# A factorization tower on one core: the first tile's shifted rows made with VectorE copies and TensorE transposes, and one block's gathers spread over five tiles

## The chip, the cores and the metric

The kernel runs on one core of a Trainium2 chip. The time is that of the device in microseconds (us) from one execution, and the median of several. The profile is of one execution; its times are us from the first instruction of the span.

## What is computed

From 32 tables (rows of 32 floats) one row each is gathered for each of 512 samples. The fields are crossed with each other in two layers, and a small dense tower follows:

```python
e = jnp.stack([tbl_0[ids[:, 0]], ..., tbl_31[ids[:, 31]]], axis=1)   # 512 x 32 fields x 32
x0 = prev = e
for W in (filter_0, filter_1):                                    # 32*32 x 128, 32*128 x 128
    z = jnp.einsum('bhd,bmd->bhmd', x0, prev).reshape(b, h * m, d)
    prev = jax.nn.relu(jnp.einsum('bpd,pn->bnd', z, W[0]))
    outs.append(prev)
z = jnp.sum(jnp.concatenate(outs, axis=1), axis=-1)               # 512 x 256
h = jnp.concatenate([z, dense_ctx], axis=1)
h = jnp.maximum(h @ W_top1 + b_top1, 0.0)
h = jnp.maximum(h @ W_top2 + b_top2, 0.0)
y = h @ W_top3
```

## The kernel before

**Tiles.** The 512 samples are four blocks of 128. A block has 32 coordinates, taken four at a time, so there are 32 tiles: eight to a block, each with 128 samples and 4 coordinates, 512 columns. Tiles run in pairs (`over_pairs`, L216): pair -1, in which only the preparation of tiles 0 and 1 takes place, pair 0, a loop over pairs 1 to 14, and pair 15. Each engine has its own queue and walks the same order, a tile being 16 steps.

**Rows.** GpSimd gathers with one indirect DMA for each field and block (L306), 32 to a block. At the start it issues all 32 of block 0, waits until they have landed and sets `s_rows` (L366); then come 26 of block 1 (`EARLY`, L367), and the other six spread over tile 0 (L370). Those of blocks 2 and 3 go into `next_rows`, four a tile over eight tiles.

**Layer 1 of a tile.** ScalarE writes `staged` from the rows (L409), four copies of the 32 fields for each coordinate. TensorE transposes it, one transpose for each of the four coordinates (L662), and ScalarE copies the result from PSUM to `x_rep` (L424): partition 32q + f holds field f. SP then makes `rolled` from `x_rep` with DMAs (`shift`, L275): for each j of four, four DMAs that write x_rep's rows from 4j + q on to partition group q (L283), and one for the fifth j (L288), 17 to a tile. VectorE multiplies `rolled[:, j]` with `x_rep` for each j (`product1`, L515), TensorE sums five matmuls of these products in the bank `acc1` (`layer1`, L671), each of which the trace shows as two matmuls. ScalarE writes relu of it (`cur1_hi`, L431), VectorE the rest that the shorter float format lost (`cur1_lo`, L521) and the running sum (L249). `s_sum1` tells that the bank may be written again, and the next tile's first layer 1 matmul waits for it.

**Layer 2 of a tile** (`mix`, L684 to L686). In each of 16 steps two banks, each from three matmuls (high by high, low by high, high by low part), 96 to a tile. VectorE scales and adds up the even steps straight from PSUM (L552), ScalarE scales the odd ones into `terms` (L451), which GpSimd adds to `acc_p` (L334) and folds at the tile's end (L340, L345).

**Order of the work around the change.** Layer 1 of a tile is prepared in the steps of the tile ahead of it, and for tiles 0 and 1 ahead of anything else. `stage` waits for `s_rows` and for the transposes of the tile ahead, as `staged` is one buffer; `copy_x` waits for all five products of the tile ahead, as `x_rep` is one buffer. TensorE's first instruction waits for the weights, the next for `staged`; layer 1 of tile 1 starts when `s_sum1` of tile 0 is set, and the bank matmuls of tile 0 follow it on TensorE's queue.

**Other preparation.** SP loads the weights; `dense` and `w_dense` come with three DMAs each, after VectorE has zeroed the buffers. VectorE makes the low parts of the second layer's weights (L497).

Of the kernel before, what the change touches and what calls it, by code (L numbers as in the profile page):

```python
# [33 lines left out]
ALU = mybir.AluOpType  # L34
# [3 lines left out]
P = 128  # L38
B, F, D = 512, 32, 32
N1 = N2 = 128  # L40
DENSE = 16
H1, H2 = 512, 256
Q = P // F
# [11 lines left out]
PER_STEP = HG * ED  # L55
UNITS = G * PER_STEP
J = 5
EARLY = 26
GATHER_TILES = 8
K1T = 3  # L60


# [35 lines left out]
def due(n):  # L98

    return not isinstance(n, int) or n > 0  # L100


def tower(nc, a, tables, out):
    with ExitStack() as ctx:
        def sb(name, shape, dt=F32):
            return ctx.enter_context(nc.sbuf_tensor(name, shape, dt))
# [4 lines left out]
        def sem(name):  # L111
            return ctx.enter_context(nc.semaphore(name))
# [19 lines left out]
        w_top2 = sb("w_top2_sb", [P, H1 // P, H2])  # L132
        w_top3 = sb("w_top3_sb", [P, H2 // P])

        staged = sb("staged", [P, TD, Q, F])
        x_rep = sb("x_rep", [P, COLS])
        rolled = sb("rolled", [P, J, COLS])
        z1 = sb("z1", [P, J, COLS])
# [25 lines left out]
        def bank_of(p, s, use):  # L164

            return banks[BANK_OF[USES.index((p, s, use))]]


        s_ids = sem("s_ids")
        s_ident = sem("s_ident")  # L170
# [12 lines left out]
        s_staged = sem("s_staged")  # L183
        s_x_t = sem("s_x_t")
        s_x_rep = sem("s_x_rep")
        s_rolled = [sem(f"s_rolled{j}") for j in range(J)]
        s_scale = sem("s_scale")
        s_z1 = sem("s_z1")
# [65 lines left out]
        @block.sync  # L254
        def _(sp):
            sp.dma_start(ids[:], a["ids"]).then_inc(s_ids, 16)
            sp.dma_start(ident[:], a["ident"]).then_inc(s_ident, 16)
            sp.dma_start(w1[:].rearrange("p j n -> p (j n)"), a["w1_forth"]).then_inc(s_w1_in, 16)
            sp.dma_start(w1_back[:].rearrange("p j n -> p (j n)"), a["w1_back"]).then_inc(
                s_w1_in, 16)  # L260
            sp.dma_start(w2[:], a["w2"]).then_inc(s_w2_in, 16)
            sp.dma_start(bias1[:], a["b_top1"]).then_inc(s_top_in, 16)
            sp.dma_start(bias2[:], a["b_top2"]).then_inc(s_top_in, 16)
            sp.dma_start(w_top3[:], a["w_top3"]).then_inc(s_top_in, 16)
            sp.dma_start(w_top1[:], a["w_top1"][0:2 * P].rearrange("(k p) n -> p k n", p=P)
                         ).then_inc(s_top_in, 16)
# [8 lines left out]
            def shift(tile):  # L275

                sp.wait_ge(s_x_rep, tile + 1)
# [21 lines left out]
        DENSE_IN = 6 * 16  # L299

        @block.gpsimd
        def _(pool):
            def gather(dest, of_ids, fields):

                for f in fields:
                    nc.gpsimd.indirect_dma_start(  # L306
                        out=dest[:, f, :], out_offset=None, in_=tables[f],
                        in_offset=bass.IndirectOffsetOnAxis(ap=of_ids[:, f:f + 1], axis=0),
                    ).then_inc(s_gather, 16)

            def spots(fields, n):

                return [fields[len(fields) * k // n:len(fields) * (k + 1) // n] for k in range(n)]
# [34 lines left out]
            def tile_work(pair, p, gathers=(), t=None):  # L348
                tile = 2 * pair + p
                for s in range(STEPS):  # L350
                    is_last = isinstance(tile, int) and tile == NT - 1 and s == STEPS - 1
                    if live(tile) and s % WAYS == 1 and s > 1 and not is_last:
                        add_terms(tile, p, s // WAYS)
                    if s == 1 and live(tile - 1):
                        fold(tile - 1, 1 - p)
                    if s % WAYS == 1 and gathers:
                        if t is None:
                            gather(next_rows, next_ids, gathers[s // WAYS])
                        else:
# [33 lines left out]
        def _(act):  # L393
# [9 lines left out]
            def stage(tile, pair, p):  # L403

                act.wait_ge(s_rows, pair // PAIRS + 1)
                if due(tile):
# [12 lines left out]
            def copy_x(tile, par):  # L419

                act.wait_ge(s_x_t, tile + 1)
                if due(tile):
# [64 lines left out]

        @block.vector
        def _(dve):
            for part in (dense, w_dense, sum1, sum2_v, sum2_p):  # L490
                nc.vector.memset(part[:], 0.0).then_inc(s_zeroed, 1)
            nc.vector.memset(rolled[3 * F:, J - 1], 0.0).then_inc(s_zeroed, 1)
# [15 lines left out]
            dve.wait_ge(s_zeroed, 6)  # L508

            def product1(tile, j):  # L510
                dve.wait_ge(s_rolled[j], 16 * (Q if j < J - 1 else 1) * (tile + 1))
# [83 lines left out]
            def pair_of_tiles(pair):  # L595
                for p in range(2):
                    tile = 2 * pair + p
                    for s in range(STEPS):
# [15 lines left out]
                        if isinstance(tile, int) and tile == NT - 1 and s == 1:  # L614
# [4 lines left out]
                                in_=sum1[:].rearrange("p t (d b) -> p t b d", d=TD), op=ALU.add,  # L619
                                axis=AXX).then_inc(s_sums1, 1)  # L620

            over_pairs(dve, pair_of_tiles)
            sum_relu2_v(NT - 1, LAST, (NT - 1) % 2)
            last_terms((NT - 1) % 2)
# [5 lines left out]
        def _(pe):  # L630
# [25 lines left out]
            def transposes(tile, p):  # L656

                x_t = bank_of(p, X_T, "x_t")
                pe.wait_ge(s_staged, tile + 3)
                bank_free(tile, p, X_T, "x_t")  # L660
                for d in range(TD):
                    last = nc.tensor.transpose(x_t[:, P * d:P * (d + 1)],  # L662
                                               staged[:, d].rearrange("p q f -> p (q f)"), ident[:])
                last.then_inc(s_x_t, 1)

            def layer1(tile, j):

                pe.wait_ge(s_z1, J * tile + j + 1)
                if j == 0 and due(tile):
                    pe.wait_ge(s_sum1, tile)  # L670
                nc.tensor.matmul(acc1[:], w1[:, j], z1[:, j], start=j == 0,  # L671
                                 stop=j == J - 1).then_inc(s_l1, 1)
# [135 lines left out]
```

## Time and profile before

| | us |
|---|---|
| median of three runs | 977.8 |
| the three runs | 976.78, 977.8, 979.1 |
| the profiled execution | 979.53 |
| its span, first to last instruction | 977.3 |
| busy: TensorE / VectorE / GpSimd / ScalarE | 903.6 / 770.2 / 758.5 / 640.6 |

The span is cut into 40 slices of 24.4 us; a digit is the busy share in tenths. The chain of waits goes back from the last instruction to what released each step; printed in order of time it reads like a log of the start. The timeline lists an engine's instructions with start, duration and count; what is in brackets is the idle time ahead of them and what ended it. The stretches give each engine's busy time and count of instructions between two times, the granted clock of TensorE as a share of 2.4 GHz, and the DMA engines' load.

### The profile page before, as it was taken

What the parts mean: (1) busy time and instruction counts of PE and PEld (TensorE: products, weight loads), DVE (VectorE), ACT (ScalarE), POOL (GpSimd) and SP (SyncE); (2) the same over time, 40 slices, a digit from 0 to 9 for tenths busy, and PEclk for the clock granted to TensorE, in tenths of its full rate; (3) what the DMA queues carried; (4) which work ended last, traced back from release to release, by engine and by line L of the source; (5) the groups of instructions that cost most, each with busy time, mean ns of one, the idle gap of its engine ahead of it and who ended that gap; (6) DMA issues with size and microseconds to landing.
All of it is one profiled execution on the core that took longest, in us unless ns stands there. A gap on an engine that the chain in (4) does not pass through costs nothing.

```text
span 977.3 us, 18038 instructions
## 1 busy us (share of the span) xinstructions
PE 903.6 (92%) x3574; PEld 657.5 (67%) x3574; DVE 770.2 (79%) x2356; ACT 640.6 (66%) x2191; POOL 758.5 (78%) x421
## 2 busy tenths in 40 slices
PE   0049999999999999999999999999999999999998
PEld 0017777777777777777677777777776777777674
DVE  4026988888888888888878888888978898887993
ACT  2016677677777677777677677767776667677573
POOL 7677877677788889888888888888876767767671
PEclk9989999999999999999999999999999999999999
DMA  5032112111111112222211112212111111111000
GB/s 179 12 88 58 43 41 52 52 51 51 44 42 41 40 48 54 53 54 53 53 32 41 40 50 53 54 53 54 44 39 33 39 50 51 51 51 47 5 1 1
DMA packets 34421, 46.33 MB, mean 47 GB/s; under 512 B 11393, under 2 KB 14209, under 8 KB 34274
## 3 DMA queue, kind: packets, MB, share of 16 engines
q1 hardware_dynamic: 30306, 44.02, 16.3%
q0 software_dynamic: 4096, 2.11, 1.6%
q8 instruction: 6, 0.10, 0.0%
q14 instruction: 13, 0.11, 0.0%
HBM read 6.23 MB, written 0.00 MB: 6 GB/s over the span
## 4 chain that ended last, share of the span: by engine, by line
PE 82%; DVE 8%; issue 4%; POOL 3%; SPq 1%; DMA 1%; DVEq 0%; ACT 0%; POOLq 0%
PE bank L684 22%; PE bank L686 22%; PE bank L685 22%; PE acc L671 14%; DVE acc_v L552 4%; POOL rows L306 3%; DVE z L515 2%; PE bank L662 2%; SPq L283 1%; PE bank L744 1%; DVE sum_v L249 0%; DVE sum L249 0%; DMA rolled<-x_rep 0%; DVE sums L617 0%; PE bank L739 0%
## 5 line engine op out<-in xcount | busy, mean ns | idle before, releaser
L334 POOL TENSOR_TENSOR acc_p<-acc_p,terms 128x1024 f32<-128x1024 f32 x223 | 550.4, 2468 | 155.6 <-ACT terms L451 152.7
L552 DVE SCALAR_TENSOR_TENSOR acc_v<-bank,scale,acc_v 128x128 f32<-128x128 f32 x1984 | 534.8, 340 | 129.7 <-PE bank L686 129.3
L451 ACT ACTIVATE terms<-bank,scale 128x128 f32<-128x128 f32 x1792 | 488.1, 383 | 205.4 <-PE bank L686 195.9
L684 PE MATMUL bank<-w_hi,cur_hi 128*128 128x512 f32 x1024 | 471.0, 460 | 3.0 <-DVE acc_v L552 3.0
L686 PE MATMUL bank<-w_hi,cur_lo 128*128 128x512 f32 x1024 | 406.1, 397 | 0.0
L685 PE MATMUL bank<-w_lo,cur_hi 128*128 128x512 f32 x1024 | 405.3, 396 | 0.0
L684 PEld LDWEIGHTS bank<-w_hi,cur_hi 128*128 128x128 f32 x1024 | 193.2, 189 | 86.9 <-DVE acc_v L552 39.0
L685 PEld LDWEIGHTS bank<-w_lo,cur_hi 128*128 128x128 f32 x1024 | 193.8, 189 | 76.2 <-issue 37.4
L686 PEld LDWEIGHTS bank<-w_hi,cur_lo 128*128 128x128 f32 x1024 | 193.2, 189 | 46.8
L671 PE MATMUL acc<-z,w 128*128 128x512 f32 x320 | 170.7, 616 | 19.6 <-DVE z L515 14.4
L515 DVE TENSOR_TENSOR z<-rolled,x_rep 128x512 f32<-128x512 f32 x160 | 142.1, 889 | 47.2 <-DMA rolled<-x_rep 45.3
L451 ACT ACTIVATE acc_p<-bank,scale 128x128 f32<-128x128 f32 x256 | 69.7, 383 | 58.2 <-PE bank L686 58.2
L671 PEld LDWEIGHTS acc<-z,w 128*128 128x128 f32 x320 | 55.6, 193 | 43.6 <-DVE z L515 28.1
L306 POOL DMA_INDIRECT rows<-in_tbl,ids_sb x64 | 64.5, 1008 | 22.8 <-issue 17.2
L306 POOL DMA_INDIRECT next_rows<-in_tbl,next_ids x64 | 72.4, 1131 | 10.6 <-issue 6.8
L662 PE MATMUL bank<-ident_sb,staged 128*128 128x128 f32 x128 | 20.1, 282 | 48.5 <-ACT staged L409 48.5
L409 ACT ACTIVATE staged<-rows 128x512 f32 (+1 forms) x32 | 38.5, 1203 | 30.5 <-POOLq L366 29.4
L662 PEld LDWEIGHTS bank<-ident_sb,staged 128*128 128x128 f32 x128 | 16.5, 146 | 53.6 <-issue 49.6
L340 POOL TENSOR_TENSOR acc_p<-acc_p 128x512 f32<-128x512 f32 x31 | 44.9, 1448 | 3.3 <-DMA rows<-in_tbl,ids_sb 1.6
L424 ACT ACTIVATE x_rep<-bank 128x512 f32<-128x512 f32 x32 | 20.7, 648 | 16.1 <-PE bank L662 16.1
L345 POOL TENSOR_TENSOR acc_p<-acc_p 128x256 f32<-128x256 f32 x31 | 23.0, 742 | 3.6 <-POOL acc_p L340 2.3
L249 DVE SCALAR_TENSOR_TENSOR sum_v<-acc_v,sum_v 128x256 f32 (+1 forms) x32 | 25.3, 791 | 0.0
(53 smaller groups left out, 177.1 us busy)
## 6 DMA issues: line engine op xcount, KB each, us to landing
rolled<-x_rep SPq DMA_DIRECT2D x512, 64.0 KB, 2.0
rolled<-x_rep SPq DMA_DIRECT2D x32, 192.0 KB, 2.5
w<-in_w SPq DMA_DIRECT2D x1, 2048.0 KB, 8.9
rows<-in_tbl,ids_sb POOLq DMA_INDIRECT x64, 2.5
w_top_sb<-in_w_top SPq DMA_DIRECT2D x2, 512.0 KB, 9.4
next_rows<-in_tbl,next_ids POOLq DMA_INDIRECT x64, 2.6
w<-in_w_forth SPq DMA_DIRECT2D x1, 320.0 KB, 3.7
w_back<-in_w_back SPq DMA_DIRECT2D x1, 320.0 KB, 4.2
```

Source lines behind the costliest of these rows:

```text
L306: nc.gpsimd.indirect_dma_start(out=dest[:, f, :], out_offset=None, in_=tables[f], in_offset=bass.IndirectOffsetOnAxis(ap=of_ids[:, f:f + 1 ...
L334: nc.gpsimd.tensor_tensor(acc4_p[:, par], acc4_p[:, par], terms[:, place], ALU.add).then_inc(s_added_p, 1)
L340: nc.gpsimd.tensor_tensor(acc4_p[:, par, :, 0:2], acc4_p[:, par, :, 0:2], acc4_p[:, par, :, 2:4], ALU.add).then_inc(s_folded, 1)
L409: nc.scalar.activation(staged[:], src.to_broadcast([P, TD, Q, F]), ACT.Copy).then_inc(s_staged, 1)
L451: last = nc.scalar.activation(dest[:, c, hh], bank[:, N2 * hh:N2 * (hh + 1)], ACT.Copy, scale=scale[:, par, h, d:d + 1])
L515: nc.vector.tensor_tensor(z1[:, j], rolled[:, j], x_rep[:], ALU.mult).then_inc(s_z1, 1)
L552: nc.vector.scalar_tensor_tensor(out=total, in0=src, scalar=x_h, in1=total, op0=ALU.mult, op1=ALU.add).then_inc(s_added_v, 1)
L662: last = nc.tensor.transpose(x_t[:, P * d:P * (d + 1)], staged[:, d].rearrange("p q f -> p (q f)"), ident[:])
L671: nc.tensor.matmul(acc1[:], w1[:, j], z1[:, j], start=j == 0, stop=j == J - 1).then_inc(s_l1, 1)
L684: nc.tensor.matmul(bank[:], hi, w2_hi[:, g], start=True, stop=False)
L685: nc.tensor.matmul(bank[:], hi, w2_lo[:, g], start=False, stop=False)
L686: nc.tensor.matmul(bank[:], lo, w2_hi[:, g], start=False, stop=True).then_inc(s_mixed, 1)
```

## The change

The first tile no longer goes through SP. VectorE copies from `staged` into `rolled` the fields shifted by 4j + q for each of four j (`move_first`, four copies of 128x512, ahead of everything else in VectorE's loop). TensorE transposes each of them, and for the fifth j a slice of `staged`, into a bank of its own (`first_rolled`); the first tile's products read these banks and `x_first`, a new buffer for the first tile's x. `staged` has two halves, one for each tile of a pair, and the waits that guarded the single buffers are moved by one tile. TensorE's share of pair -1 is written out in `first_layer1`: after a mark that GpSimd sets behind 27 gathers it issues eight matmuls of the identity by weights into `acc1`, whose result nobody reads, then the transposes and layer 1 of tile 0, with the transposes of tile 1 behind the first matmul of layer 1. SP's `shift` begins with tile 1.

Of block 1, 11 gathers are issued early and 21 are spread over tiles 0 to 4; the wait for them and the mark `s_rows` come after tile 5. `dense` and `w_dense` are laid out on the host and loaded with one DMA each without a wait; two memsets go, and the rows of `z1` that no product writes are zeroed instead of those of `rolled`.

```diff
-EARLY = 26
+EARLY = 11
+LATE_TILES = 5
+WARM = 8
+NEARLY = 5
...
-        staged = sb("staged", [P, TD, Q, F])
+        staged = sb("staged", [P, 2, TD, Q, F])
+        x_first = sb("x_first", [P, COLS])
...
+        banks_rolled = [bank for bank in banks
+                        if bank.name not in {bank_of(p, X_T, "x_t").name for p in range(2)}]
...
-            sp.wait_ge(s_zeroed, 2)
-            for r in range(0, 3 * F, F):
-                sp.dma_start(dense[r:r + DENSE], a["dense"]).then_inc(s_dense_in, 16)
-                sp.dma_start(w_dense[r:r + DENSE], a["w_top1"][2 * P:]).then_inc(s_dense_in, 16)
+            sp.dma_start(dense[:], a["dense"]).then_inc(s_dense_in, 16)
+            sp.dma_start(w_dense[:], a["w_dense"]).then_inc(s_dense_in, 16)
...
-            shift(0)
-            with sp.Fori(1, NT) as tile:
+            shift(1)
+            with sp.Fori(2, NT) as tile:
                 shift(tile)
...
-            gather(rows[:, 0], ids[:, 0], range(F))
+            gather(rows[:, 0], ids[:, 0], range(F - NEARLY))
+            pool.sem_inc(s_nearly, 1)
+            gather(rows[:, 0], ids[:, 0], range(F - NEARLY, F))
             pool.wait_ge(s_gather, 16 * F)
             pool.sem_inc(s_rows, 1)
             gather(rows[:, 1], ids[:, 1], range(EARLY))
             tile_work(-1, 0)
             tile_work(-1, 1)
-            tile_work(0, 0, spots(range(EARLY, F), G), 1)
+            late = spots(range(EARLY, F), LATE_TILES * G)
+            for k in range(PER_BLOCK - 2):
+                tile_work(k // 2, k % 2, late[k * G:(k + 1) * G], 1)
             pool.wait_ge(s_gather, 16 * F * 2)
             pool.sem_inc(s_rows, 1)
-            tile_work(0, 1)
-            with pool.Fori(1, PAIRS - 1) as pair:
-                tile_work(pair, 0)
-                tile_work(pair, 1)
...
-                if due(tile):
+                if due(tile - 1):
                     act.wait_ge(s_x_t, tile)
                 src = rows_of(pair, p).rearrange("p o f d -> p d o f")
-                nc.scalar.activation(staged[:], src.to_broadcast([P, TD, Q, F]),
+                nc.scalar.activation(staged[:, p], src.to_broadcast([P, TD, Q, F]),
                                      ACT.Copy).then_inc(s_staged, 1)
...
-                if due(tile):
+                if due(tile - 1):
                     act.wait_ge(s_z1, J * tile)
-                nc.scalar.activation(x_rep[:], bank_of(par, X_T, "x_t")[:],
+                dest = x_rep if due(tile) else x_first
+                nc.scalar.activation(dest[:], bank_of(par, X_T, "x_t")[:],
                                      ACT.Copy).then_inc(s_x_rep, 1)
...
+                rows = slice(0, P if j < J - 1 else 3 * F)
                 if due(tile):
+                    shifted, x = rolled[rows, j], x_rep[rows]
+                    dve.wait_ge(s_rolled[j], 16 * (Q if j < J - 1 else 1) * tile)
                     dve.wait_ge(s_l1, J * (tile - 1) + j + 1)
-                nc.vector.tensor_tensor(z1[:, j], rolled[:, j], x_rep[:], ALU.mult).then_inc(
-                    s_z1, 1)
+                else:
+                    shifted, x = banks_rolled[j][rows], x_first[rows]
+                    dve.wait_ge(s_x_rep, 1)
+                    dve.wait_ge(s_first[j], 1)
+                nc.vector.tensor_tensor(z1[rows, j], shifted, x, ALU.mult).then_inc(s_z1, 1)
+
+            def move_first():
+
+                dve.wait_ge(s_staged, 1)
+                for j in range(J - 1):
+                    of_d = staged[:, 0].rearrange("p d q f -> p d (q f)")
+                    moved = bass.AP(tensor=of_d.tensor, offset=of_d.offset + Q * j,
+                                    ap=[list(step) for step in of_d.ap[:2]] + [[1, Q], [1, F]])
+                    nc.vector.tensor_copy(rolled[:, j].rearrange("p (d q f) -> p d q f", d=TD, q=Q),
+                                          moved).then_inc(s_moved, 1)
...
+            def first_rolled(j):
+
+                for d in range(TD):
+                    if j < J - 1:
+                        rows, of_d = P, rolled[:, j, P * d:P * (d + 1)]
+                        pe.wait_ge(s_moved, j + 1)
+                    else:
+                        rows = 3 * F
+                        of_d = staged[:, 0, d].rearrange("p q f -> p (q f)")
+                        of_d = of_d[:, F // 2:F // 2 + rows]
+                    last = nc.tensor.transpose(banks_rolled[j][0:rows, P * d:P * (d + 1)], of_d,
+                                               ident[:])
+                last.then_inc(s_first[j], 1)
+
+            def first_layer1():
+
+                pe.wait_ge(s_nearly, 1)
+                for _ in range(WARM):
+                    nc.tensor.matmul(acc1[:], ident[:], w2[:, 0], start=True, stop=True)
+                transposes(-2, 0)
+                first_rolled(J - 1)
+                for j in range(J - 1):
+                    first_rolled(j)
+                layer1(0, 0)
+                transposes(-1, 1)
+                for j in range(1, J):
+                    layer1(0, j)
...
-            over_pairs(pe, pair_of_tiles)
+            first_layer1()
+            pair_of_tiles(0)
+            with pe.Fori(1, LAST) as pair:
+                pair_of_tiles(pair)
+            pair_of_tiles(LAST)
```

## Rows read from the trace of the kernel before

**Rows 1.** The page's span, TensorE's busy time, its slices and granted clock
```profile
span 977.3 us, 18038 instructions
...
PE 903.6 (92%) x3574; PEld 657.5 (67%) x3574; DVE 770.2 (79%) x2356; ACT 640.6 (66%) x2191; POOL 758.5 (78%) x421
...
PE   0049999999999999999999999999999999999998
...
PEclk9989999999999999999999999999999999999999
```

**Rows 2.** Chain of waits in order of time: start us, us, what
```profile
44.88 2.36 DMA rows<-in_tbl,ids_sb
...
47.30 1.08 ACT staged L409
...
48.52 1.10 PE bank L662 x4
...
50.27 0.58 SPq L283
...
59.75 2.59 DMA rolled<-x_rep
...
63.11 2.07 PE acc L671 x2
...
66.07 0.61 ACT x_rep L424
...
68.63 2.15 DMA rolled<-x_rep
...
71.41 0.70 DVE sum L249
...
72.24 2.05 PE acc L671 x2
74.29 0.43 PE bank L684
...
76.69 0.23 PE bank L684
...
89.06 0.44 PE bank L662 x4
89.50 0.86 PE acc L671 x2
```

**Rows 3.** Timeline of GpSimd: start us, us, instruction, count, idle time before
```profile
13.85 1.98 POOL L306 DMA_INDIRECT rows<-in_tbl,ids_sb  x1 [0.30 <-issue]
...
38.64 0.94 POOL L306 DMA_INDIRECT rows<-in_tbl,ids_sb  x1 [0.30 <-issue]
...
48.03 0.94 POOL L306 DMA_INDIRECT rows<-in_tbl,ids_sb  x1 [2.21 <-DMA rows<-in_tbl,ids_sb]
...
185.24 2.40 POOL L334 TENSOR_TENSOR acc_p<-acc_p,terms 128x1024 f32<-128x1024 f32 x1 [0.30 <-ACT terms L451]
```

**Rows 4.** Timeline of VectorE
```profile
12.66 4.63 DVE L497 TENSOR_TENSOR w_lo<-w,w_hi 128x1024 fp32r<-128x1024 f32 x4 [4.92 <-ACT w_hi L397]
...
62.36 1.36 DVE L515 TENSOR_TENSOR z<-rolled,x_rep 128x512 f32<-128x512 f32 x2 [2.17 <-DMA rolled<-x_rep]
67.67 0.69 DVE L521 SCALAR_TENSOR_TENSOR cur_lo<-acc,cur_hi 128x512 fp32r<-128x512 f32 x1 [3.94 <-ACT cur_hi L431]
...
185.54 2.64 DVE L515 TENSOR_TENSOR z<-rolled,x_rep 128x512 f32<-128x512 f32 x1 [0.18 <-issue]
```

**Rows 5.** Stretches: length, busy us (instructions) by engine, granted clock, DMA; three tiles
```profile
core 0: us, PE busy (x) PEld busy (x) DVE busy (x) ACT busy (x) POOL busy (x), PEclk, DMA share, GB/s
...
55.30:59.30 4.00, 3.73 (x4) 1.00 (x4) 0.69 (x1) 0.00 (x0) 2.87 (x4) 1.00 0.47 123
...
156.61:183.98 27.37, 27.37 (x113) 20.23 (x111) 22.31 (x74) 19.67 (x70) 19.93 (x10) 1.00 0.17 46
183.98:212.51 28.53, 27.63 (x113) 20.14 (x111) 24.22 (x74) 19.65 (x70) 19.32 (x10) 1.00 0.17 45
323.10:350.48 27.38, 27.38 (x113) 20.23 (x111) 23.19 (x74) 19.67 (x70) 23.81 (x14) 1.00 0.18 48
```

More of the change, by code:

```diff
@@ L185, in tower @@
         s_x_rep = sem("s_x_rep")
+        s_nearly = sem("s_nearly")
+        s_moved = sem("s_moved")
+        s_first = [sem(f"s_first{j}") for j in range(J)]
         s_rolled = [sem(f"s_rolled{j}") for j in range(J)]
@@ L264, in _ @@
             sp.dma_start(w_top3[:], a["w_top3"]).then_inc(s_top_in, 16)
-            sp.dma_start(w_top1[:], a["w_top1"][0:2 * P].rearrange("(k p) n -> p k n", p=P)
+            sp.dma_start(w_top1[:], a["w_top1"].rearrange("(k p) n -> p k n", p=P)
                          ).then_inc(s_top_in, 16)
@@ L268, in _ @@
                 s_top_in, 16)
-            sp.wait_ge(s_zeroed, 2)
-            for r in range(0, 3 * F, F):
-                sp.dma_start(dense[r:r + DENSE], a["dense"]).then_inc(s_dense_in, 16)
-                sp.dma_start(w_dense[r:r + DENSE], a["w_top1"][2 * P:]).then_inc(s_dense_in, 16)
+            sp.dma_start(dense[:], a["dense"]).then_inc(s_dense_in, 16)
+            sp.dma_start(w_dense[:], a["w_dense"]).then_inc(s_dense_in, 16)
             def shift(tile):
+                again = not isinstance(tile, int)
                 sp.wait_ge(s_x_rep, tile + 1)
                 for j in range(J - 1):
-                    if due(tile):
+                    if again:
                         sp.wait_ge(s_z1, J * (tile - 1) + j + 1)
@@ L284, in shift @@
                             s_rolled[j], 16)
-                if due(tile):
+                if again:
                     sp.wait_ge(s_z1, J * tile)
@@ L298, in tower @@
         TOP_IN = 5 * 16
-        DENSE_IN = 6 * 16
+        DENSE_IN = 2 * 16
         @block.gpsimd
@@ L405, in stage @@
                 act.wait_ge(s_rows, pair // PAIRS + 1)
-                if due(tile):
+                if due(tile - 1):
                     act.wait_ge(s_x_t, tile)
                 src = rows_of(pair, p).rearrange("p o f d -> p d o f")
-                nc.scalar.activation(staged[:], src.to_broadcast([P, TD, Q, F]),
+                nc.scalar.activation(staged[:, p], src.to_broadcast([P, TD, Q, F]),
                                      ACT.Copy).then_inc(s_staged, 1)
@@ L421, in copy_x @@
                 act.wait_ge(s_x_t, tile + 1)
-                if due(tile):
+                if due(tile - 1):
                     act.wait_ge(s_z1, J * tile)
-                nc.scalar.activation(x_rep[:], bank_of(par, X_T, "x_t")[:],
+                dest = x_rep if due(tile) else x_first
+                nc.scalar.activation(dest[:], bank_of(par, X_T, "x_t")[:],
                                      ACT.Copy).then_inc(s_x_rep, 1)
@@ L489, in _ @@
         def _(dve):
-            for part in (dense, w_dense, sum1, sum2_v, sum2_p):
+            for part in (sum1, sum2_v, sum2_p):
                 nc.vector.memset(part[:], 0.0).then_inc(s_zeroed, 1)
-            nc.vector.memset(rolled[3 * F:, J - 1], 0.0).then_inc(s_zeroed, 1)
+            nc.vector.memset(z1[3 * F:, J - 1], 0.0).then_inc(s_zeroed, 1)
             dve.wait_ge(s_w1_in, 32)
@@ L507, in _ @@
                                         s_dense_f, 1)
-            dve.wait_ge(s_zeroed, 6)
+            dve.wait_ge(s_zeroed, 4)
             def product1(tile, j):
-                dve.wait_ge(s_rolled[j], 16 * (Q if j < J - 1 else 1) * (tile + 1))
+                rows = slice(0, P if j < J - 1 else 3 * F)
                 if due(tile):
+                    shifted, x = rolled[rows, j], x_rep[rows]
+                    dve.wait_ge(s_rolled[j], 16 * (Q if j < J - 1 else 1) * tile)
                     dve.wait_ge(s_l1, J * (tile - 1) + j + 1)
-                nc.vector.tensor_tensor(z1[:, j], rolled[:, j], x_rep[:], ALU.mult).then_inc(
-                    s_z1, 1)
+                else:
[11 more added lines that the diff above has]
+                                          moved).then_inc(s_moved, 1)
             def relu_lo(tile, par):
@@ L620, in pair_of_tiles @@
                                 axis=AXX).then_inc(s_sums1, 1)
+            move_first()
             over_pairs(dve, pair_of_tiles)
@@ L662, in transposes @@
                     last = nc.tensor.transpose(x_t[:, P * d:P * (d + 1)],
-                                               staged[:, d].rearrange("p q f -> p (q f)"), ident[:])
+                                               staged[:, p, d].rearrange("p q f -> p (q f)"),
+                                               ident[:])
                 last.then_inc(s_x_t, 1)
+            def first_rolled(j):
[8 more added lines that the diff above has]
+                    last = nc.tensor.transpose(banks_rolled[j][0:rows, P * d:P * (d + 1)], of_d,
+                                               ident[:])
+                last.then_inc(s_first[j], 1)
[11 more added lines that the diff above has]
+                    layer1(0, j)
             def layer1(tile, j):
@@ L779, in laid, with in_groups @@
         return np.ascontiguousarray(x)
+    def in_groups(x):
+        one = np.concatenate([x, np.zeros((F - len(x), x.shape[1]), x.dtype)])
+        return laid(np.concatenate([one] * 3))
     f0 = np.asarray(inputs["L0_rec_filter_0"])[0]
@@ L791 @@
         "w2": laid(f1.reshape(F, N1, N2).transpose(1, 0, 2).reshape(P, G, COLS)),
-        "dense": laid(np.asarray(inputs["dense_ctx"]).T),
+        "dense": in_groups(np.asarray(inputs["dense_ctx"]).T),
+        "w_dense": in_groups(np.asarray(inputs["W_top1"])[2 * P:]),
         "b_top1": laid(np.asarray(inputs["b_top1"]).reshape(H1 // P, P).T),
         "b_top2": laid(np.asarray(inputs["b_top2"]).reshape(H2 // P, P).T),
-        "w_top1": laid(inputs["W_top1"]),
+        "w_top1": laid(np.asarray(inputs["W_top1"])[0:2 * P]),
         "w_top2": laid(inputs["W_top2"]),
```

## The prediction

> **What bounds the kernel now.** Three views, in this order. The page first [rows 1]: TensorE is busy for 903.6 of 977.3 us, and the slices show where the other 70 lie. They are nearly all in the first three slices, 73 us; from then on TensorE stands at nine tenths. So a change is worth either what it takes from the start or what it does to the pace of the 32 tiles.
>
> The chain of waits in order of time then gives the start step by step [rows 2]. The 32 gathers of block 0 leave GpSimd one behind the other (1.25 us from start to start, as 38.64 to 39.6 and a gap in [rows 3]); the last lands at 47.2. ScalarE stages the first tile to 48.38, TensorE transposes it (1.10), ScalarE copies it to x_rep (0.61), and then SP issues 17 DMAs of some 0.63 each from 50.27; the last lands at 62.3. Only then can the fifth product be made [rows 4] and the fifth layer 1 matmul start, whose neighbour starts at 63.11. The second tile is chained behind it: its x_rep is written at 66.07 to 66.68, its first four DMAs have landed at 70.78, a product and the sum of relu follow, and TensorE takes up the pair of tiles at 72.24. I call this point the handover: from it on TensorE waits for hardly anything.
>
> The stretches by tile say what the pace is [rows 5]. A tile without gathers takes 27.37 us with TensorE busy throughout, one with four gathers 27.38. One of the early tiles took 28.53. In it a product of VectorE lasted 2.64 in place of 0.68 [rows 4]; it began 0.3 us after a GpSimd add that lasts to 187.64 [rows 3], and TensorE waited for the product.
>
> **The clock** must be read with care. The stretch 55.30 to 59.30 lists a granted clock of 1.00 [rows 5], but a layer 1 pair at 63.11 or 72.24 takes 2.07 or 2.05 and one at 89.50 takes 0.86 [rows 2]; four matmuls in that stretch were busy for 3.73, which is the low level. I go by durations. A bank matmul takes 0.43 at the low level (1.2 GHz) and 0.23 at the high one (2.4 GHz). After the idle time before 72.24 the clock stayed low up to 76.69; one pair and six bank matmuls took 4.45, where 0.86 + 6 x 0.23 = 2.2 would do. A cold restart cost 2.2.
>
> **The first tile, worked out** on the time axis of before.
> - Start. Gathers and staging are as before: 48.38. The mark that GpSimd sets between gathers 27 and 28 is an instruction that before doesn't have there; between 0 and one gap between gathers (0.3), I take 0. The smaller memsets, the merged dense loads and their lost wait end by 19 us beside gathers that run to 46; I cost them at nothing. A VectorE add there stretches a gather from 0.94 to 1.98 [rows 3, 4]; if they fall on one gather more or less, the start moves by 1 us either way.
> - Warming. The mark comes at 38.64 + 0.94 = 39.6. Each of the eight matmuls is a pair as at 89.50: 0.86, or 1.7 low (twice, as 0.43 to 0.23). After 4.4 us at the low level (as from 72.24) 2.6 of them are done, and 5.4 x 0.86 = 4.6 bring the end to 48.65, 0.3 after the staging.
> - Transposes of x: 0.44 (89.06), not 1.10, so 49.1; ScalarE's copy (0.61) ends at 49.9, beside the next steps.
> - Copies. No row shows a VectorE copy. The bounds: ScalarE's copy of this size, 0.61, and a product's work held up by a 0.94 gather and its 0.3 gap, 1.25. I take the product's 0.68 [rows 4], an operation of the same size on the same engine: 48.45 + 4 x 0.68 = 51.15. However short a copy is, no more than 0.6 is won: TensorE's 24 transposes last from 48.65 to 51.3.
> - Transposes of the shifted rows: 0.44 for each of five; four lie beside the copies, the last ends at 51.6.
> - Products and layer 1. VectorE's first product waits behind the four copies on its own queue: 51.2. TensorE follows at 51.95 with five pairs and the second tile's transposes: 5 x 0.86 + 0.44 = 4.74, to 56.7. The products end at 54.6 and hide in it.
> - relu_hi 0.61, relu_lo 0.69: 58.1 with the gaps.
> - Second tile. Its transposes end at 53.25, its copy to x_rep at 53.9 (own buffers: no wait on the products). SP now sends its 17 DMAs from there; before, x_rep's end to the first product took 70.78 - 66.68 = 4.10, so 58.0. This DMA and relu_lo arrive together; neither hides much of the other being late.
> - Product 0.68, sum 0.70, 0.13 to TensorE: handover at 59.6.
>
> Gain: 72.24 - 59.6 = 12.6. At the handover TensorE has been idle from 56.7, 2.9 us. After 1.74 us the pair at 63.11 was low, so I expect the clock to fall again. Ends: stays up (2.2 back) or falls as before (0). That nearest row cost 2.07 - 0.86 = 1.2, with a tail; I price the fall at 1.6, so 0.6 comes back.
>
> **The gathers of block 1.** Of 32, eleven are issued at once and 21 spread over five tiles, about four a tile. Each adds some 1.0 of GpSimd time: 23.81 against 19.93 a tile [rows 5], under 27.4, so the adds still keep up. What waits for the rows, the staging of tile 8, comes after tile 5. The cover is GpSimd's slack of 3.5 a tile. The tiles with four gathers ran at 27.38, without the 1.2 of the tile at 183.98, because a gather in front of the add moves it off the product. That tile is tile 4, which now gets gathers: 28.53 - 27.38 = 1.2 gained. Ends: a collision of 1.2 remains or comes anew in each of two other tiles, or the next one also goes.
>
> Sum: 12.6 + 0.6 + 1.2 = 14.4 us. The span was 977.3, the profiled execution 979.5 and the median of three runs 977.8; I take the sum off the median, 963.4 us, and expect a span near 962.9.
>
> **A rule against the copies.** The row shows gathers stretched by VectorE's adds and the four adds not stretched (4.63 for four of 1024 columns [rows 4]). The Trainium skill, "SBUF — State Buffer", section "Who interferes with whom", says that a VectorE copy in a two-port mode and a GpSimd instruction exclude each other, whoever starts first, and supposes that a two-input add leaves a gather's descriptors alone; there the stretched gather differs from it. By the rule the copies and the gathers of block 1, issued from 48.03, would take turns, as in the first rival.
>
> **Rivals.**
> 1. Copies and gathers take turns: four copies behind a gather and gap each, 4 x 1.25 = 5.0 for 2.7. For it: a gather starts at 48.03 [rows 3], just before them. Against: the products at 62.36 ran at full pace among gathers. 2.3 later: 965.7. Chance 0.14.
> 2. The clock falls during the 24 transposes, before layer 1: five pairs at 1.7 and the second transposes at 0.88 cost 4.7 more: 968.1. For it: 1.74 us without matmuls was enough at 63.11. Against: TensorE isn't idle there. Chance 0.15. The Trainium skill, "TensorE: Matmul & The Clock Gate", Part 4, says that transposes don't count as busy for the clock as matmuls do; no stretch of before has transposes alone long enough to show it, and by that rule this rival is the result.
> 3. The spread gathers move collisions rather than remove them: tile 4's stays and two come: 3 x 1.2: 967.0. For it: 0.05 us decides which of the two goes first. Chance 0.10.
> 4. Warming doesn't do what it says and the clock stays low: eight matmuls last 13.6, to 53.2; six groups of transposes at 0.87 to 58.4; layer 1 and the second transposes 9.4 to 67.8; relu, product and sum 2.9 to 70.7. 1.5 gained, and 1.2 in tile 4: 975.1. Chance 0.04.
> 5. Slower: every late gather puts GpSimd's add onto a product, at 1.2 each as at 185.54. From 12 of 21 on this eats the 13.2 of the start; with all, 21 x 1.2 = 25: 989. Against: the tile of 27.38 has four gathers and no such stall. Chance 0.03.
>
> **How the numbers follow.** Forecast 963.4, chance 0.54. Down: the clock kept (1.6) and one more collision gone (1.2) reach 960.8. Up: rivals 1 to 3 end at 968.1, and half a us of start brings 968.6. Rivals 4 and 5 are outside. A measurement can tell about 0.2%, 2 us: faster holds the forecast, 1 to 3 and half of 4, 0.95; same 0.02; slower 0.03.
>
> **What would show it.** The pair that follows the sum of tile 0 starts near 59.6 of the new trace. Warming matmuls: the first two or three at 1.7, the rest at 0.86, ended by 49. Copies at 0.68; at 1.2 with gathers between, it is rival 1. Layer 1 pairs of tile 0 at 0.86 back to back; at 1.7, rival 2. Tiles 0 to 4 at 27.4 from bank matmul to bank matmul. I would be wrong above all if the second tile's first product started late, for DMA or relu_lo, since everything behind hangs on it.

## The result and the profile after

The changed kernel takes 966.75 us in the median of four runs (965.86 to 967.15), the kernel before 977.96 beside it (976.78 to 979.1): a ratio of 0.988, 95% interval 0.987 to 0.990, 11.2 us gained. Forecast were 963.4, 14.4 gained, with a range of 960.8 to 968.6. The sign, the place and most of the size were right; two terms of the sum were not, and one step was wrong though it hardly changed the time.

The page of the changed kernel, its span and slices (24.1 us each):

```profile
span 964.0 us, 18073 instructions
...
PE   0389999999999999999999999999999999999998
...
PEclk9799999999999999999999999999999999999999
```

Beside [rows 1]: TensorE now stands at nine tenths from the fourth slice, with eight tenths in the third, and the clock shows a low stretch in the second, where there was no TensorE work at all before. The chain of waits in order of time is the answer to [rows 2]:

```profile
45.68 1.08 ACT staged L418
...
46.80 1.12 PE bank L688 x4
47.92 3.50 PE bank L703 x20
51.42 0.86 PE acc L726 x2
52.28 0.44 PE bank L688 x4
52.72 3.45 PE acc L726 x8
...
56.19 0.61 ACT cur_hi L441
...
57.43 0.68 DVE z L531
58.11 0.61 DVE sum L259
...
58.86 1.10 PE acc L726 x2
```

The 17 DMAs of SP are gone from it. From the start of staging to the handover it takes 58.86 - 45.68 = 13.2, where before took 72.24 - 47.30 = 24.9 [rows 2]. What TensorE and VectorE did meanwhile, from their timelines:

```profile
23.05 8.86 PE L711 MATMUL acc<-w,ident_sb 128*128 128x512 f32 x16 [23.05 <-POOLq L374]
...
46.80 1.12 PE L688 MATMUL bank<-ident_sb,staged 128*128 128x128 f32 x4 [14.89 <-ACT staged L418]
...
46.86 1.44 DVE L540 COPY rolled<-staged 128x512 f32<-128x512 f32 x4 [28.55 <-ACT staged L418]
49.73 0.69 DVE L531 TENSOR_TENSOR z<-bank,x_first 128x512 f32<-128x512 f32 x1 [1.44 <-PE bank L703]
50.59 2.48 DVE L531 TENSOR_TENSOR z<-bank,x_first 128x512 f32<-128x512 f32 x4 [0.16 <-PE bank L703]
```

The first line is the surprise: the warming matmuls (L711) ran from 23.05 to 31.91, and TensorE then stood idle for 14.89. The matmuls had been released by GpSimd's mark, which came at 22.9, as the 15th of GpSimd's gathers ended. The 27th, behind which the mark stands in the program, ended 15 us later, at 37.84:

```profile
21.92 0.95 POOL L315 DMA_INDIRECT rows<-in_tbl,ids_sb  x1 [0.30 <-issue]
...
36.90 0.94 POOL L315 DMA_INDIRECT rows<-in_tbl,ids_sb  x1 [0.30 <-issue]
```

The stretches show the clock, which was back at the low level when the transposes began, rose before they ended, and stayed up over the idle time before the handover:

```profile
36.83:46.80 9.97, 0.00 (x0) 0.00 (x0) 0.00 (x0) 1.07 (x1) 6.06 (x7) 0.50 0.09 12
46.80:50.48 3.68, 3.68 (x17) 3.64 (x18) 2.13 (x5) 1.57 (x2) 2.77 (x4) 0.50 0.06 9
50.48:51.26 0.78, 0.78 (x9) 0.78 (x9) 0.67 (x2) 0.00 (x0) 0.78 (x1) 1.00 0.22 21
...
56.20:58.86 2.66, 0.00 (x1) 0.04 (x1) 1.89 (x3) 0.79 (x2) 2.05 (x3) 1.00 0.45 114
```

The last number but two is the granted clock. And tiles 1 to 4, cut at each tile's first bank matmul as in [rows 5]:

```profile
86.56:113.93 27.37, 27.37 (x113) 20.22 (x111) 23.34 (x74) 19.78 (x70) 23.68 (x14) 1.00 0.19 50
113.93:141.78 27.85, 27.42 (x113) 20.23 (x111) 23.65 (x74) 20.29 (x72) 24.54 (x14) 1.00 0.20 51
141.78:169.62 27.84, 27.41 (x113) 20.23 (x111) 23.09 (x74) 19.65 (x70) 23.29 (x14) 1.00 0.19 48
169.62:199.43 29.81, 27.69 (x113) 20.16 (x111) 25.51 (x74) 19.63 (x70) 23.69 (x14) 1.00 0.18 45
```

They take 112.9 us together. In the kernel before tile 4 took 28.53 [rows 5] and the other three were like its tile of 27.37, 110.6 in all. So the spread gathers cost 2.3 where 1.2 was to come back.

The span went from 977.3 to 964.0, 13.3 us. Put together from the two traces: 1.6 from an earlier staging (45.68 for 47.30), 11.8 from staging to handover, 1.9 from the clock behind the handover, -2.3 in tiles 1 to 4, 0.2 elsewhere. Most of the 1.6 isn't in the medians: the profiled execution of before was the slowest that was timed (979.53), that of the changed kernel the fastest of its four, and the runs below show staging anywhere from 45.5 to 46.5, with the old start too (46.07 and 46.51). Without it 11.7 are left, beside 11.2 in the medians.

### The profile page after: what moved, and what is told of

Read it like the earlier page. It is cut to its first block, busy times and chain, and to the rows that moved or that the text cites. A ratio compares the mean times of both kernels' runs of the same rounds, so it can differ in the third digit from the quotient of the medians.

```text
span 964.0 us, 18073 instructions
## 1 busy us (share of the span) xinstructions
PE 909.9 (94%) x3610; PEld 662.6 (69%) x3610; DVE 768.9 (80%) x2358; ACT 640.5 (66%) x2191; POOL 757.0 (79%) x421
## 4 chain that ended last, share of the span: by engine, by line
PE 84%; DVE 8%; issue 4%; POOL 3%; DVEq 0%; DMA 0%; ACT 0%; POOLq 0%
PE bank L739 22%; PE bank L741 22%; PE bank L740 22%; PE acc L726 14%; DVE acc_v L577 4%; POOL rows L315 3%; DVE z L531 2%; PE bank L688 2%; PE bank L803 1%; DVE sum L259 1%; DVE sum_v L259 0%; DVE sums L642 0%; PE bank L798 0%; PE bank L703 0%; PE bank L782 0%
## 5 line engine op out<-in xcount | busy, mean ns | idle before, releaser
L726 PE MATMUL acc<-z,w 128*128 128x512 f32 x320 | 166.0, 602 | 10.7 <-DVE z L531 6.7
L531 DVE TENSOR_TENSOR z<-rolled,x_rep 128x512 f32<-128x512 f32 (+1 forms) x155 | 137.4, 887 | 3.1 <-DMA rolled<-x_rep 1.2
L711 PE MATMUL acc<-w,ident_sb 128*128 128x512 f32 x16 | 8.9, 716 | 23.1 <-POOLq L374 23.1
```

What stands on the lines that cost most here:

```text
L531: nc.vector.tensor_tensor(z1[rows, j], shifted, x, ALU.mult).then_inc(s_z1, 1)
```

## The experiments

All are compared with the kernel before, run beside them on the same chip (977.6 to 978.0). The changed kernel was not run beside them again: what is said against its 966.75 compares medians taken apart, between which the kernel before moved by 0.4.

**No warming.** The mark behind 27 gathers was seen at 22.9, 16.7 us earlier than forecast.

```diff
-WARM = 8
+WARM = 0
```

> The changed kernel without its eight warming matmuls (they write a bank that nobody reads). Theory: in the changed kernel's trace GpSimd's mark is seen at 22.9, not at 39.6; the matmuls ran from 23.05 to 31.91, and the granted clock was back at the low level from 36.83, ten us before the first transposes at 46.80. So they do nothing, and the time stays at 966.7 +- 1; the first transposes take 1.1 for four here too, and the clock rises some 3.7 us after they start, during transposes alone. Rival: the warming lets the clock rise sooner in the transposes; without it layer 1 of tile 0 runs at the low level, five pairs at 1.7 in place of 0.9, and the time is 970 to 971.

966.44 (966.35 to 967.05), ratio 0.9885, 0.987 to 0.990: nothing lost. Two of its stretches:

```profile
46.75:50.90 4.15, 4.15 (x20) 4.11 (x21) 2.49 (x6) 1.58 (x2) 3.23 (x4) 1.00 0.06 12
...
51.41:56.30 4.89, 4.89 (x16) 2.11 (x14) 1.72 (x3) 0.60 (x1) 3.78 (x4) 1.00 0.20 52
```

and TensorE's timeline:

```profile
46.75 1.08 PE L688 MATMUL bank<-ident_sb,staged 128*128 128x128 f32 x4 [46.75 <-ACT staged L418]
...
48.48 3.10 PE L703 MATMUL bank<-ident_sb,rolled 128*128 128x128 f32 x16
51.41 1.02 PE L726 MATMUL acc<-z,w 128*128 128x512 f32 x2
```

The clock column says 1.00 before its first change is on record, as in [rows 5]; the durations tell more. Four transposes take 1.08 at first, and the layer 1 pair at 51.41 takes 1.02, which is the high level (2.05 at the low one [rows 2]); the first change on record is the rise at 50.90. TensorE had done nothing before 46.75 and nothing but transposes up to the pair at 51.41. So the transposes raised the clock by themselves. The eight matmuls are without effect in the changed kernel; this is shown.

**Warming up to the staging.** 24 matmuls in place of 8, from the same early mark.

```diff
-WARM = 8
+WARM = 24
```

> The changed kernel with 24 warming matmuls in place of 8, so that they last from 23.05 up to the staging: 8.86 for the first eight, then 16 at 0.86, to 45.6; staging ends at 46.75. Theory: the clock is high when the transposes start; x's four take 0.44 in place of 0.9, layer 1 of tile 0 ends some 1.8 earlier, and the handover comes 1.5 to 1.8 earlier: 965.0. The copies (0.36 each) end by 48.3 and don't limit. Rival: the second tile's DMA (4.1 from x_rep's end to the product) or VectorE sets the handover, and the time stays at 966.7.

965.88 (963.87 to 966.34), ratio 0.9879, 0.986 to 0.990. TensorE's timeline:

```profile
23.04 23.40 PE L711 MATMUL acc<-w,ident_sb 128*128 128x512 f32 x48 [23.04 <-POOLq L374]
46.62 0.66 PE L688 MATMUL bank<-ident_sb,staged 128*128 128x128 f32 x4 [0.18 <-ACT staged L418]
...
47.55 1.91 PE L703 MATMUL bank<-ident_sb,rolled 128*128 128x128 f32 x16
...
56.90 1.10 PE L726 MATMUL acc<-z,w 128*128 128x512 f32 x2 [2.71 <-DVE sum L259]
```

In the trace the theory holds: the 16 transposes of the shifted rows take 1.91 in place of 2.85 or 3.10, and from staging (45.47) to handover it is 11.4 for 13.2. The profiled execution is also the fastest, 963.87; the median moved by 0.9 against the changed kernel, which the intervals don't separate. So 1.8 of the start is the clock's, and the time alone would not have shown it. The other three runs list a mean clock of 0.998, the profiled one 1.000; the version with both repairs below also lists 0.998, and its trace shows the clock falling at the handover. That these three lost their gain there is likely, but not shown. The DMA of the second tile didn't hold the handover back here either: x_rep ended at 51.39, and the product started at 55.47, right behind cur_lo (the relu_lo of the prediction).

**The place of the gathers.** One early gather more, so that the 20 late ones fall behind every second add (the first, third, ... of a tile), as those of blocks 2 and 3 do. With 21 over 40 places they slip by one place in tile 2.

```diff
-EARLY = 11
+EARLY = 12
```

> The changed kernel with 12 early gathers in place of 11: the 20 late ones then lie behind every second add from the first tile on, as the gathers of blocks 2 and 3 do; in the changed kernel they slip by one place from tile 2 on. Theory: it is the place of a gather that puts GpSimd's adds onto the products of VectorE: tiles 2, 3 and 4 fall from 27.85, 27.84 and 29.81 to 27.4, 3.4 us in all: 963.3. Rival: gathers of block 1 cost this wherever they lie: 966.7, with tiles 2 to 4 together above 85.

962.90 (962.76 to 965.12), ratio 0.9854, 0.984 to 0.987: 3.9 us less than the changed kernel. Tiles 2 to 4:

```profile
114.94:142.22 27.28, 27.28 (x113) 20.25 (x111) 23.09 (x74) 19.66 (x70) 23.73 (x14) 1.00 0.19 49
142.22:169.49 27.27, 27.27 (x113) 20.26 (x111) 23.14 (x74) 19.61 (x70) 23.70 (x14) 1.00 0.18 46
169.49:196.76 27.27, 27.27 (x112) 20.25 (x111) 22.86 (x74) 19.60 (x70) 23.72 (x14) 1.00 0.20 52
```

GpSimd is as busy as in the changed kernel (23.7, and 23.3 to 24.5 there), and TensorE never waits. What differs is seen at the start of tile 4, in GpSimd and VectorE of the changed kernel:

```profile
170.71 0.96 POOL L315 DMA_INDIRECT rows<-in_tbl,ids_sb  x1
171.69 2.37 POOL L343 TENSOR_TENSOR acc_p<-acc_p,terms 128x1024 f32<-128x1024 f32 x1
...
171.18 3.44 DVE L531 TENSOR_TENSOR z<-rolled,x_rep 128x512 f32<-128x512 f32 x1 [0.18 <-issue]
```

and of the one with odd places:

```profile
169.05 5.20 POOL L343 TENSOR_TENSOR acc_p<-acc_p,terms 128x1024 f32<-128x1024 f32 x2
174.40 1.24 POOL L315 DMA_INDIRECT rows<-in_tbl,ids_sb  x1
...
171.06 0.95 DVE L531 TENSOR_TENSOR z<-rolled,x_rep 128x512 f32<-128x512 f32 x1 [0.18 <-issue]
```

In the first a gather stands ahead of the tile's last add, and the product, begun during the gather, comes to an end 0.56 after the add. In the second the gather follows the add, the product gets in between two adds (0.95), and the pair of adds is stretched instead (5.20 for 4.8).

**The other places.** The same twelve and twenty, each late gather moved by one place.

```diff
-            late = spots(range(EARLY, F), LATE_TILES * G)
+            late = [[EARLY + k // 2] if k % 2 == 0 else [] for k in range(LATE_TILES * G)]
```

> Twelve early gathers as in the run with odd spots, and the 20 late ones each moved by one place, behind the other adds of each tile. Theory: the place alone decides. A gather ahead of a tile's last add pushes this add onto the next tile's products: 0.5 at the end of each of the five tiles and 2.0 more at the start of tiles 2 and 4, as in the changed kernel's tiles 2 to 4: 6.4 over the run with odd spots, 969. Rival: the number of gathers (or one gather more that is issued early) made the difference: 963.

968.09 (967.02 to 970.30), ratio 0.9907, 0.989 to 0.992: 5.2 above the odd places, with the same gathers in number. Tiles 0 to 4 took 27.89, 27.92, 27.82, 27.85 and 29.81. The 0.5 at the end of each tile is there, the 2.0 at the start of tile 4 too; the 2.0 that I expected at the start of tile 2 isn't, and why not stays open.

**The old gathers behind the new start.**

```diff
-EARLY = 11
-LATE_TILES = 5
+EARLY = 26
+LATE_TILES = 1
```

> The changed kernel with the gathers of block 1 laid as before: 26 early, 6 in tile 0. Theory: the spreading is not what gained. Tiles 1 to 3 take 27.4, tile 4 28.5 with the one collision of before: 2.0 us less than in the changed kernel, 964.7; GpSimd is busy with gathers up to 79 while its first add is ready at 68, and the four places of terms take up most of that, so up to 1.5 may come back in tile 0. Rival: the late adds hold ScalarE and then TensorE for the ten us: 974 or more, and the spreading is a needed part.

970.54 (968.61 to 971.85), ratio 0.9919, 0.990 to 0.994. My theory fell here: the spreading does gain, 3.8 us against this. Tiles 0 to 2 took 29.84, 30.63 and 28.51. GpSimd is at its gathers up to 78.93, and from there on it runs behind:

```profile
77.99 0.94 POOL L315 DMA_INDIRECT rows<-in_tbl,ids_sb  x1 [0.30 <-issue]
...
111.31 12.76 POOL L343 TENSOR_TENSOR acc_p<-acc_p,terms 128x1024 f32<-128x1024 f32 x5
...
116.58 2.76 DVE L531 TENSOR_TENSOR z<-rolled,x_rep 128x512 f32<-128x512 f32 x1
...
121.93 2.69 DVE L531 TENSOR_TENSOR z<-rolled,x_rep 128x512 f32<-128x512 f32 x1
```

The four places of `terms` do take up the wait, as I said. The price comes a tile later: in making up for it GpSimd adds without a gap, and two products meet these adds. The rest of tile 0 is the clock, which in this run fell at the handover:

```profile
58.80:65.63 6.83, 6.15 (x13) 4.18 (x14) 2.73 (x8) 0.16 (x1) 5.24 (x6) 0.50 0.41 112
```

It fell once more in tile 1, when TensorE had waited 1.97 for the sum behind the first of these two products:

```profile
120.09 1.91 PE L726 MATMUL acc<-z,w 128*128 128x512 f32 x2 [1.97 <-DVE sum L259]
...
120.24:123.66 3.42, 3.42 (x7) 2.01 (x8) 3.42 (x8) 0.00 (x0) 3.28 (x2) 0.50 0.00 0
```

So what tile 2 lost (28.51, with TensorE busy throughout) is the clock, and the second product cost nothing. The clock is in the median too: the four runs list mean clocks from 0.986, the profiled one, to 0.993, which is what three of the changed kernel's four runs list. The run at 0.993 took 968.61, so with the clock alike the spreading of the change is worth some 2 and not 3.8, an estimate from one run.

**Spreading alone,** in the kernel before: 12 early gathers, the others in the odd places of five tiles, the first tile left as it was.

```diff
-EARLY = 26
+EARLY = 12
+LATE_TILES = 5
...
-            tile_work(0, 0, spots(range(EARLY, F), G), 1)
+            late = spots(range(EARLY, F), LATE_TILES * G)
+            for k in range(PER_BLOCK - 2):
+                tile_work(k // 2, k % 2, late[k * G:(k + 1) * G], 1)
...
```

> The kernel before with its first tile as it was, and the gathers of block 1 spread as in the run with odd spots (12 early, 20 over five tiles). Theory: with the late start of before the 26 early gathers ended before the first add was due, so spreading brings only the collision of tile 4: 1.2 less, 976.4. Rival: spread gathers gain 4 to 8 here too, as they did behind the new start: 970 to 974.

976.22 (975.60 to 976.77) beside 978.01, ratio 0.9981, 0.9972 to 0.9991: 1.8 gained, of which tile 4's collision is 1.2 (27.28 for 28.53). With it the two parts of the change can be laid out as a table of medians, in us:

| gathers of block 1 | old first tile | new first tile |
|---|---|---|
| as before (26 early) | 977.6 to 978.0 | 970.5 |
| spread as in the change (11 early) | not run | 966.75 |
| spread in odd places (12 early) | 976.2 | 962.9 |

By the medians the new first tile alone is worth 7, spreading in odd places alone 2, both 15. Of the 6 beyond the sum some 2 are the clock that fell in the runs with the old gathers (970.54 against the run of 968.61). The rest is GpSimd's: the earlier start takes from it the time in which its early gathers were hidden.

**The loads alone,** in the kernel before: `dense` and `w_dense` with one DMA each, without the wait and without two memsets.

```diff
-            sp.wait_ge(s_zeroed, 2)
-            for r in range(0, 3 * F, F):
-                sp.dma_start(dense[r:r + DENSE], a["dense"]).then_inc(s_dense_in, 16)
-                sp.dma_start(w_dense[r:r + DENSE], a["w_top1"][2 * P:]).then_inc(s_dense_in, 16)
+            sp.dma_start(dense[:], a["dense"]).then_inc(s_dense_in, 16)
+            sp.dma_start(w_dense[:], a["w_dense"]).then_inc(s_dense_in, 16)
...
-            for part in (dense, w_dense, sum1, sum2_v, sum2_p):
+            for part in (sum1, sum2_v, sum2_p):
...
```

> The kernel before with one part of the change alone: dense and w_dense laid out on the host, one DMA each, no wait, two memsets less. Theory: VectorE's add of the layer 1 weights starts 1.1 earlier, between other gathers, and fewer gathers are stretched; staging of the first tile starts at 45.5 in place of 47.3, and the time is 976.0. Rival: the 1.6 of earlier staging came from elsewhere (the mark between the gathers, the order of GpSimd's program), and the time is 977.6 with staging at 47.3.

978.06 (ten runs, 976.50 to 978.75) beside 977.64, ratio 1.0002, 0.999 to 1.001. Staging started at 46.51, in the middle of the two forecasts, and the time didn't move. This part is worth nothing that can be measured.

**One x buffer.** Tile 0's x in `x_rep` again, with the old wait of tile 1's copy.

```diff
-                if due(tile - 1):
+                if due(tile):
                     act.wait_ge(s_z1, J * tile)
-                dest = x_rep if due(tile) else x_first
+                dest = x_rep
...
-                    shifted, x = banks_rolled[j][rows], x_first[rows]
+                    shifted, x = banks_rolled[j][rows], x_rep[rows]
```

> The changed kernel without the first tile's own x buffer: tile 0's x goes into x_rep, and the copy of tile 1's x waits for the five products of tile 0, as before. Theory: in the changed kernel the products end at 53.07 and the copy starts at 52.75, so the copy starts 0.4 later, and the first product of tile 1 comes at most 0.4 later: 967.1, within 0.4 of the changed kernel. Rival: the own buffer carries a good part of the gain, since the second tile's DMAs start from this copy: 969 or more.

967.79 (966.62 to 968.70), ratio 0.9894, 0.988 to 0.991. The copy of tile 1's x now follows the last product of tile 0 (53.89, done at 54.49). The first product of tile 1 starts at 58.53, 0.04 behind the end of cur_lo (57.80, 0.69), and the chain of waits leads through the DMA, which landed at 58.51; in the changed kernel the product started at 57.43, 0.08 before cur_lo ended. So without its own buffer the DMA just comes last, and TensorE waits 2.84 in place of 2.70: the buffer is worth some 0.1 in this trace. The 1.0 between the medians isn't resolved by their spread, and the clock rose 6.0 after staging here, 4.8 in the changed kernel's trace.

**Both repairs, and the handover.** 24 warming matmuls and the odd places together, and then, beside these, the first six bank matmuls of tile 0 ahead of tile 1's first layer 1 matmul on TensorE:

```diff
-EARLY = 11
+EARLY = 12
...
-WARM = 8
+WARM = 24
```

> The changed kernel with 24 warming matmuls and 12 early gathers together. Theory: the two are independent, one in the start (handover 2.0 earlier in its trace), one in tiles 2 to 4 (3.8 less), so 962.9 - 1.5 = 961.4, with tiles 0 to 5 at 27.3 and the handover near 57. Rival: an earlier handover moves the adds of GpSimd against the products, and stalls come back: 962.9 or more.

962.00 (961.14 to 962.53), ratio 0.984, 0.982 to 0.985. Tiles 2 to 4 took 27.28 each, and staging to handover 11.4; both repairs are there in the trace. The gain over the odd places alone is 0.9 for 1.5, as the clock fell again at this handover: the pair there took 1.42 and tile 0 28.76.

```profile
57.60 1.42 PE L726 MATMUL acc<-z,w 128*128 128x512 f32 x2 [2.70 <-DVE sum L259]
```

The swap of the six bank matmuls is this edit:

```diff
                     for s in range(STEPS):
...
+                        ahead = isinstance(tile, int) and tile == 0 and s == 0
+                        if ahead:
+                            mix(tile, p, s)
                         for j in range(J):
...
-                        if live(tile):
+                        if live(tile) and not ahead:
                             mix(tile, p, s)
```

> The version with both (24 warming matmuls, 12 early gathers), and TensorE does the six bank matmuls of tile 0's first step ahead of the first layer 1 matmul of tile 1. Theory: at the handover TensorE waits for VectorE's product and sum, 1.3 after cur1_lo is ready; the bank matmuls need only cur1_lo, so they start 1.3 earlier and hide the product and the sum: 960.0. Rival: the second tile's DMA is what comes last, or the bank matmuls then wait elsewhere: 961.4.

959.33 (959.25 to 959.74), ratio 0.981, 0.980 to 0.982: 2.7 less than without the swap, twice what was expected, and faster than both kernels. The timelines of TensorE and VectorE:

```profile
56.48 0.50 PE L739 MATMUL bank<-w_hi,cur_hi 128*128 128x512 f32 x1 [1.41 <-DVE cur_lo L546]
...
57.99 1.02 PE L726 MATMUL acc<-z,w 128*128 128x512 f32 x2
...
56.40 0.69 DVE L531 TENSOR_TENSOR z<-rolled,x_rep 128x512 f32<-128x512 f32 x1
57.01 0.68 DVE L259 SCALAR_TENSOR_TENSOR sum<-acc,sum 128x512 f32<-128x512 f32 x1
```

TensorE waits 1.41 in place of 2.7, and the product and the sum lie under the bank matmuls. The rest fits the clock: the six bank matmuls ahead of the pair take 0.39 to 0.50 (0.63 where the clock had fallen, as in the run with the old gathers), all five runs list a mean clock of 1.0, and they lie within 0.5 us, where the other kernels spread over 0.7 to 3.3. That list is no proof by itself, as this trace has no change of the clock on record, not even the rise in the warming. Without the swap four of five runs list 0.998; the fifth, at 1.0, took 961.14. By that one run the swap is worth 1.8 and the kept clock 0.9.

## Why the prediction was right or wrong

**Start.** Right in the main: the loads cost and gain nothing. Staging began 1.6 earlier in the changed kernel's trace, outside the 1 us either way that I allowed, but most of that is chance: with the old first tile it began at 46.07 and 46.51 in two other traces, one of them with the old loads, and with the new one at 45.47 to 46.35 in nine. That half a us comes from the change isn't ruled out.

**Warming: wrong.** I put the mark at the end of the 27th gather, 39.6. It came at 22.9, when GpSimd had just ended its 15th. So in these traces the increment, an instruction of the sequencer, did not wait for the gathers ahead of it to run; 12 were still to come. Rival 4 was right in that the warming doesn't do what it says, wrong in its price: 975 supposed that nothing else would raise the clock.

**Transposes and rival 2: the rule fell.** TensorE's transposes ran low at first, so that the step from staging to handover took 13.2 for the 12.3 that I had. But they did not lose the clock, they raised it, with nothing ahead of them when the warming was left out. The Trainium skill, "TensorE: Matmul & The Clock Gate", Part 4, speaks against this; for these fp32 transposes the trace decides.

**Copies and rival 1.** 0.36 a copy, half of the product's time that I took, and four in 1.44 beside gathers of 1.00 and 1.06. They didn't take turns. As the prediction said, shorter copies are worth nothing much, since TensorE's transposes set the start of layer 1. The exclusion that the Trainium skill states in "SBUF — State Buffer", section "Who interferes with whom", isn't seen between copies and gathers here; between VectorE's products and GpSimd's adds it is, in the 2.64 of [rows 4] and the 3.44 of after. Whether the copies ran in a two-port mode, which that rule asks for, no view shows.

**Second tile and handover.** Right: relu_lo (cur_lo in the views) and the DMA arrive together, the product follows cur_lo without a gap, the sum comes last.

**The clock at the handover: mis-sized.** I took 0.6 back for a fall that would surely come. It fell in two of the eight traces with this handover, after idle times of 2.7 to 3.0 in all of them; in the changed kernel's trace it stayed, and 1.9 came back. The ends, 0 and 2.2, were right, and one number in between was of no use. The low end of the range is also off by its own terms: 1.6 and 1.2 below 963.4 is 960.6, not 960.8.

**The gathers: the step that failed.** "A gather in front of the add moves it off the product" was read off tiles whose gathers lie behind the odd adds. I took the count of four a tile from the diff and not the places: 21 gathers over 40 places slip from the odd to the even ones in tile 2. The term was +1.2 and measured -2.3. Rival 3, collisions moved and not removed, is what happened, at 3.6 for its price and 967.0. Its reason, the 0.05 us that decide which goes first, was not the cause, and its three times 1.2 came as 0.5, 0.5 and 2.4 in tiles 2 to 4, so that it met the time so closely is in part luck. With the places in order the sum holds, again in part by luck: 962.9 against a forecast of 963.4, as the longer transposes (0.9) and the kept clock (1.3) nearly cancel. I also had the wrong idea of what the spreading is for. I priced it at the collision of tile 4; behind the new start it is worth more (7.6 by the medians in the odd places, some 2 of it the clock), since otherwise GpSimd is late for two tiles.

## What to carry to other kernels

When a start is shortened, look for what was hidden in it: here an engine's early work lost its cover, and the two parts of the change were worth 7 and 2 alone but 15 together, some 2 of it by the clock. Where two engines get into each other's way, the place of an instruction decides and not the load, so copy the places of a stretch that is known to run clean, one by one. A mark that is to tell how far an engine has got should come from the work itself, which no run here tried; behind queued work it came 15 us early.

## What the runs showed of the hardware

- GpSimd's increment behind 27 gathers came at 22.9, when the 15th had ended, 12 gathers ahead of its place.
- Transposes alone raised TensorE's clock: 20 of them in the 4.15 us up to 50.90, with no other TensorE work before.
- After 2.7 to 3.0 us of idle TensorE at the handover the clock fell in two of eight traces. In tile 1 of the run with the old gathers it fell after 1.97; after 1.41, in the trace of the last version, the matmuls kept their high pace.
- A VectorE copy of 128x512 fp32 within SBUF took 0.36 a piece in a row, half of a two-input product's 0.68, among gathers that were stretched from 0.94 to 1.07 at most.
